# Moving the late layer-norm statistics from VectorE to ScalarE in an adaLN block with attention and a mixture of experts

## The edit

The sums and sums of squares of a late normalisation move to ScalarE, as activations with accumulated outputs (Identity with scale -1/C, then Square with the negative mean as bias), placed after the first and second copies of the step's turned probabilities. GpSimd computes the root in two operations. VectorE applies with `(x - mean) * a` and `* rstd + b`, two operations for each of two tiles. VectorE's k=0 is now applied for sequence `it + 2` where k=1 stood, and k=1 of `it + 2` at the end of the step; `keep_x1` moves to place 4, ahead of `load_late`, which stays there.

```diff
--- before.py
+++ after.py
@@ -708,8 +708,6 @@
             load_late(LATE_RING + 1)
             for it in range(NIT):
                 l, s = it // B, it % B
-                if it + 2 < B:
-                    keep_x1(it + 2)
                 if it - 1 in PIECES:
                     store_piece(it - 1)
                 if it in PIECES:
@@ -733,6 +731,8 @@
                         turn_halves(it + 1, range(N_QK1))
                     if p == 3 and it % HB == HB - 1 and it > HB:
                         begin(it // HB)
+                    if p == 4 and it + 2 < B:
+                        keep_x1(it + 2)
                     if p == 4 and it + 2 + LATE_RING < B:
                         load_late(it + 2 + LATE_RING)
                     if p == 6 and it == HB:
@@ -1140,6 +1140,31 @@
                 A.copy(x[:, ST * b:ST * b + ST, :].rearrange("p a b -> p (a b)"),
                        psum[:, [0, 1, 6, 7][b % 4], 0:S]).then_inc(sem("yt_copied"), 1)
 
+            def norm_statistics(s, k):
+
+                src = late_x[:, s % LATE_RING] if k else x[:, seq_tiles(s), :]
+                if k:
+                    act.wait_ge(sem("x1_ready"), s + 1)
+                    at_least(act, "x_started", s)
+                else:
+                    at_least(act, "x1_ready", s)
+                    if s < LATE:
+                        act.wait_ge(sem("yt_copied"), s + 1)
+                    else:
+                        t_was_read(act, ("late", (s - LATE) // 2))
+                for t in range(ST):
+                    ins = A.activation(norm_junk[:, k, t, :], src[:, t, :], ACT.Identity, scale=-1.0 / C,
+                                       accum_out=norm_mean[:, k, t:t + 1])
+                ins.then_inc(sem("norm_mean"), 1)
+                act.wait_ge(sem("norm_mean"), 2 * s + k + 1)
+                for t in range(ST):
+                    ins = A.activation(norm_junk[:, k, t, :], src[:, t, :], ACT.Square, bias=norm_mean[:, k, t:t + 1],
+                                       accum_out=norm_var[:, k, t:t + 1])
+                ins.then_inc(sem("norm_var"), 1)
+
+            for s, k in ((0, 0), (0, 1), (1, 0)):
+                norm_statistics(s, k)
+
             def copy_late(k):
 
                 t_is_full(act, ("late", k))
@@ -1318,6 +1343,8 @@
                 place_end(it, 4)
                 if now:
                     copy_probs(it, 0)
+                if it + 2 < B:
+                    norm_statistics(it + 2, 1)
                 if old:
                     copy_logits(it - 1)
                 place(it, 5)
@@ -1330,6 +1357,8 @@
                     share_out(it - 1)
                 if now:
                     copy_probs(it, 1)
+                if it + 3 < B:
+                    norm_statistics(it + 3, 0)
                 if old:
                     copy_ranks(it - 1)
                 if now:
@@ -1366,7 +1395,10 @@
             def norm_root(s, k):
 
                 pool.wait_ge(sem("norm_var"), 2 * s + k + 1)
-                G.tensor_tensor(norm_rstd[:, k, :], norm_var[:, k, :], minus_half[:, 0:ST], ALU.pow) \
+                G.tensor_scalar(norm_rstd[:, k, :], norm_var[:, k, :], 1.0 / C, EPS, ALU.mult, ALU.add) \
+                    .then_inc(sem("norm_safe"), 1)
+                pool.wait_ge(sem("norm_safe"), 2 * s + k + 1)
+                G.tensor_tensor(norm_rstd[:, k, :], norm_rstd[:, k, :], minus_half[:, 0:ST], ALU.pow) \
                     .then_inc(sem("norm_root"), 1)
 
             norm_root(0, 0)
@@ -1443,14 +1475,12 @@
                 now, coming, old = 0 <= it < NIT, it + 1 < NIT, it >= 1
                 if old:
                     normalise(it - 1, 3, (2, 4))
-                if it + 2 < B:
-                    norm_root(it + 2, 1)
                 if it >= 2:
                     scatter(it - 2)
                 if coming:
                     root(it + 1)
-                if now and it + 3 < B:
-                    norm_root(it + 3, 0)
+                if now and it + 2 < B:
+                    norm_root(it + 2, 0)
                 if now:
                     normalise(it, 0)
                 if old:
@@ -1462,10 +1492,10 @@
                     gather(it + 2)
                 if coming:
                     rope_adds(it + 1, range(N_QK1))
-                if it == -1:
-                    norm_root(it + 3, 0)
                 if now:
                     normalise(it, 2)
+                if it + 2 < B:
+                    norm_root(it + 2, 1)
                 if B <= it + 2 < NIT and (it + 2) % HB == 0:
                     gather(it + 2)
                 if now:
@@ -1668,22 +1698,6 @@
             synthesise(low1[0], 0, syn[0], S // 2, syn[0])
             V.memset(done_flags[:, 3:4], 0.0).then_inc(sem("syn_ready"), 1)
 
-            def norm_statistics(s, k):
-
-                xs = x[:, seq_tiles(s), :]
-                src = late_x[:, s % LATE_RING] if k else xs
-                if k == 0 and s < LATE:
-                    dve.wait_ge(sem("yt_copied"), s + 1)
-                if k == 0 and s >= LATE:
-                    t_was_read(dve, ("late", (s - LATE) // 2))
-                step(V.tensor_reduce(norm_mean[:, k, :], src, AX, ALU.add))
-                step(V.tensor_scalar(norm_mean[:, k, :], norm_mean[:, k, :], 1.0 / C, None, ALU.mult))
-                step(V.tensor_tensor(xs, src, per_row(norm_mean[:, k, :]), ALU.subtract))
-                for t in range(ST):
-                    ins = V.tensor_tensor_reduce(norm_junk[:, k, t, :], xs[:, t, :], xs[:, t, :], 1.0 / C, EPS,
-                                                 ALU.mult, ALU.add, norm_var[:, k, t:t + 1])
-                ins.then_inc(sem("norm_var"), 1)
-
             def norm_apply(s, k):
 
                 xs = x[:, seq_tiles(s), :]
@@ -1691,11 +1705,14 @@
                 if k == 0:
                     dve.wait_ge(sem(f"late_in{s % LATE_RING}"), 32 * (s // LATE_RING + 1))
                 dve.wait_ge(sem("norm_root"), 2 * s + k + 1)
+                src = late_x[:, s % LATE_RING] if k else xs
                 for t in range(ST):
-                    ins = V.scalar_tensor_tensor(xs[:, t, :], xs[:, t, :], norm_rstd[:, k, t:t + 1], coeff[:, 2 * k, :],
-                                                 ALU.mult, ALU.mult)
+                    ins = V.scalar_tensor_tensor(xs[:, t, :], src[:, t, :], norm_mean[:, k, t:t + 1], coeff[:, 2 * k, :],
+                                                 ALU.add, ALU.mult)
                 step(ins)
-                ins = V.tensor_tensor(xs, xs, coeff[:, 2 * k + 1:2 * k + 2, :].broadcast_to([P, ST, C]), ALU.add)
+                for t in range(ST):
+                    ins = V.scalar_tensor_tensor(xs[:, t, :], xs[:, t, :], norm_rstd[:, k, t:t + 1],
+                                                 coeff[:, 2 * k + 1, :], ALU.mult, ALU.add)
                 if k == 0:
                     step(ins)
                     xr = late_x[:, s % LATE_RING]
@@ -1705,7 +1722,6 @@
                     ins.then_inc(sem("x_started"), 1)
 
             for s, k in ((0, 0), (0, 1), (1, 0)):
-                norm_statistics(s, k)
                 norm_apply(s, k)
 
             def second_half(it):
@@ -1904,21 +1920,17 @@
                 if old:
                     copy_o(it - 1, 2)
                     invert(it - 1, 3, (2, 4))
-                if it + 2 < B:
-                    norm_statistics(it + 2, 1)
                 if coming and it + 1 >= B:
                     combine(it + 1)
                 place(it, 1)
                 if now:
                     mask_and_max(it, 1)
-                if now and it + 3 < B:
-                    norm_statistics(it + 3, 0)
                 if old:
                     copy_o(it - 1, 3)
                 if now:
                     invert(it, 0)
-                if it + 2 < B:
-                    norm_apply(it + 2, 1)
+                if now and it + 2 < B:
+                    norm_apply(it + 2, 0)
                 if now:
                     second_half(it)
                 if now and it % HB == HB - 1:
@@ -1933,8 +1945,6 @@
                 if now:
                     mask_and_max(it, 2)
                     invert(it, 1)
-                if now and it + 3 < B:
-                    norm_apply(it + 3, 0)
                 place(it, 3)
                 if coming:
                     rope(it + 1, range(N_QK1))
@@ -1955,9 +1965,9 @@
                 if old:
                     route(it - 1)
                 place(it, 7)
+                if it + 2 < B:
+                    norm_apply(it + 2, 1)
                 if it == -1:
-                    norm_statistics(it + 3, 0)
-                    norm_apply(it + 3, 0)
                     second_half(it)
 
             def finish(s):
```

## What the kernel has to compute

```python
mod = (silu(c) @ wmod).reshape(16, 6, 1, 128)            # sa, ca, ga, sb, cb, gb
h = layernorm(x) * (1 + ca) + sa                          # x is (16, 256, 128)
x = x + ga * wavelet_linear_attention(h)                  # ends in layer_norm(h + low) * gamma + beta
h = layernorm(x) * (1 + cb) + sb
x = x + gb * ffn(h)
# ffn: 4 layers of causal attention (16 heads of 64, 4 kv heads, rotary) and
# top-2 of 8 experts (128 -> 256 -> 128), each behind a root-mean-square norm
def layernorm(x): return (x - mean(x)) / sqrt(var(x) + 1e-5)
```

## Baseline

| what | value |
|---|---|
| median of 3 runs | 3035.41 us (3033.15 to 3038.66) |
| the profiled execution | 3035.97 us, span 3033.7 us |
| busy over the span | PE 85%, DVE 78%, ACT 65%, POOL 63% |
| 250 to 300 us, of 50 us | PE 40.59, DVE 39.71, ACT 34.96, POOL 34.49 |
| 600 to 650 us, of 50 us (with expert work) | PE 45.70, DVE 41.74, ACT 35.38, POOL 28.28 |
| the statistics on DVE, 32 normalisations (L1679, L1680, L1681, L1683 and its accumulator reads) | 12.9 + 10.8 + 20.7 + 21.7 + 5.1 us |
| the applying on DVE (L1695, L1698, L1702) | 27.4 + 28.5 + 19.4 us |
| ScalarE's read of an accumulated output (L1179) | 191 ns each |

### Profiler output for the unedited kernel

How to read it: one execution, slowest core, us unless ns; L and a number is a source line. 1 busy time by engine, 2 the same in 40 slices (tenths; PEclk the granted TensorE clock), 3 DMA queues, 4 the chain that set the end, 5 groups by cost and what they waited for, 6 DMA issues and landing times.

```text
span 3033.7 us, 66157 instructions
## 1 busy us (share of the span) xinstructions
PE 2584.5 (85%) x20342; PEld 2066.0 (68%) x20342; DVE 2374.6 (78%) x8495; ACT 1958.1 (65%) x6799; POOL 1897.1 (63%) x1829
## 2 busy tenths in 40 slices
PE   2377878889899998999799988999799989999772
PEld 2256656677677776777677777777578867777561
DVE  8887788888678876888688877888788877888554
ACT  2056666667677776777677776777577767677520
POOL 1146666555767776777667776676667676666344
PEclk7578899999999998999899999999899999999875
DMA  9612223576276644665366625553455516553584
GB/s 354 244 41 88 88 87 106 183 226 217 102 242 204 213 143 144 213 217 188 120 217 208 219 97 179 167 187 127 139 188 183 177 59 196 177 185 107 201 285 121
DMA packets 295867, 518.78 MB, mean 171 GB/s; under 512 B 40736, under 2 KB 166224, under 8 KB 295136
## 3 DMA queue, kind: packets, MB, share of 16 engines
q1 hardware_dynamic: 279136, 480.97, 47.5%
q0 software_dynamic: 16384, 33.59, 3.5%
HBM read 323.79 MB, written 106.73 MB: 142 GB/s over the span
## 4 chain that ended last, share of the span: by engine, by line
PE 55%; DVE 17%; POOL 11%; ACT 6%; DMA 6%; issue 3%; SPq 2%; POOLq 0%; DVEq 0%; ACTq 0%
PE psum L858 10%; PE psum L832 9%; PE psum L938 6%; PE psum L879 6%; DMA arena<-arena 5%; POOL arena L1439 4%; POOL arena L1423 4%; PE psum L988 3%; PE psum L881 2%; ACT arena L1156 2%; DVE arena L1740 2%; PE psum L990 2%; PE psum L989 2%; PE psum L918 2%; PE psum L1014 2%
## 5 line engine op out<-in xcount | busy, mean ns | idle before, releaser
L1423 POOL TENSOR_TENSOR arena<-arena 128x512 f32<-128x512 f32 (+2 forms) x640 | 773.1, 1228 | 254.7 <-DVE arena L1768 253.9
L1156 ACT ACTIVATE arena<-arena 128x128 f32<-128x128 f32 (+1 forms) x2048 | 902.1, 447 | 27.0 <-DVE arena L1761 27.0
L1165 ACT COPY arena<-psum 128x512 f32<-128x512 f32 x768 | 432.6, 589 | 378.4 <-PE psum L858 377.2
L858 PE MATMUL psum<-arena 128*128 128x128 f32 x3072 | 470.1, 289 | 109.7 <-POOL arena L1423 94.3
L1439 POOL TENSOR_TENSOR arena<-arena 128x512 f32<-128x512 f32 x320 | 402.6, 1283 | 243.4 <-DMA arena<-arena 243.2
L832 PE MATMUL psum<-arena 64*128 64x128 f32 (+1 forms) x4096 | 481.7, 360 | 52.2 <-DVE arena L1778 28.2
L858 PEld LDWEIGHTS psum<-arena 128*128 128x128 f32 x3072 | 359.8, 148 | 207.6 <-POOL arena L1423 125.6
L1740 DVE TENSOR_TENSOR arena<-psum,arena 128x512 f32<-128x512 f32 x640 | 399.2, 682 | 45.6 <-PE psum L920 44.5
L1761 DVE CUSTOM_DVE_ANT_0 arena<-psum,arena 128x256 f32<-128x256 f32 x1024 | 429.3, 419 | 0.0
L1156 ACT ACTIVATION_READ_ACCUMULATOR arena<-arena 128x1 f32 x2048 | 391.6, 191 | 0.0
L832 PEld LDWEIGHTS psum<-arena 64*128 64x128 f32 x4096 | 305.5, 196 | 117.6 <-issue 57.4
(11 more groups left out here) (207 smaller groups left out, 5580.8 us busy)
## 6 DMA issues: line engine op xcount, KB each, us to landing
gu<-gu_kept SPq DMA_DIRECT2D x320, 512.0 KB
wd<-wd_kept SPq DMA_DIRECT2D x320, 256.0 KB
arena<-arena SPq DMA_DIRECT2D x128, 384.0 KB
arena<-arena SPq DMA_DIRECT2D x128, 256.0 KB
arena<-rows_in SPq DMA_DIRECT2D x320, 64.0 KB
rows_out<-arena SPq DMA_DIRECT2D x320, 64.0 KB
rows_in<-arena SPq DMA_DIRECT2D x34, 512.0 KB, 7.6
rows_out<-arena SPq DMA_DIRECT2D x34, 512.0 KB, 13.9
```

The lines of the kernel that those rows point to most:

```text
L858: mm = T.transpose(psum[:, t_bank(key), j * P:(j + 1) * P], probs[:, q, head, tile * P:(tile + 1) * P], ident)
L1156: ins = A.activation(a, a, ACT.Exp, bias=negmax[:, q, k:k + 1], scale=-1.0, accum_out=rowsum[:, q, k:k + 1])
L1165: A.copy(turned[:, 4 * P * i:4 * P * (i + 1)], psum[:, t_bank(key), :]).then_inc(sem("t_free"), 1)
L1423: ins = G.tensor_tensor(pr, pr, r[:, :, t:t + 1].broadcast_to([P, b - a, P * (t + 1)]), ALU.mult)
```

## Forecast, written ahead of the run

No engine is full in the first steps; the path runs through VectorE, the swapping DMA, GpSimd and TensorE. Terms 12 + 12 - 9 - 4 = +11 us gave 3046 us, range 3012 to 3076 us.

## Timing with the edit

New time over old: 1.0163, so slower.

The changed kernel takes 3083.13 us (median of 4 runs, 3078.61 to 3086.5) against 3034.28 us before: a ratio of 1.0163, 95% interval 1.0137 to 1.0188, or 49 us more. The forecast was 3046 us, at most 3076 us.

What follows compares the result with a forecast made beforehand.

Steps and rivals of the forecast that it cites:

- The held swap in steps 0 to 7: SyncE's queue: second swap waits behind the ring load, TensorE's transposes about 4.7 us late; net loss 12 us in all.
- 4 us for the start: Start and end of the first step: balance within a few us, perhaps minus 4 us.
- The held fetches in steps 8 to 10: SyncE's queue: fetches of expert rows and weights are held too, costing 4 us a step, 12 us.
- The gain from taking work off VectorE: VectorE: k=0 off the path, about 4.5 us of statistics gone in each of 14 steps; worth 3 to 5 us a step.
- 9 us of pure gain in steps 11 to 13: Steps that no longer load a ring slot: gain 3 us each, 9 us.
- ScalarE's added work: ScalarE: eight activations a step, about 4 us with reads, ahead of exponentials and the ranks' copy; 1 to 2 us on the path.
- The other side: Held swap hides behind TensorE's work, VectorE's 3 us a step stays saved, near 3008 us; chance of faster 0.26.

## Afterwards

### Why the prediction was wrong in size and right in direction

The main cause of the 49 us (ratio 1.0163) is one semaphore wait in SyncE's in-order queue. The load of the next ring slot waits until k=1 of an earlier sequence has been applied. The change puts that applying at the very end of VectorE's step but leaves the load at place 4, ahead of the second partition swap and the expert fetches. The queue stood at that wait for 104.5 us between 200 and 660 us, a stretch in which it did not stand there at all before, and what stood behind it went out late: in one early step the swap left 6.0 us after its source was ready, and in step 9 the queue stood for 16.8 us and the swap left 11.1 us later in its step than before. With the load alone moved to the end of SyncE's step the changed kernel took 3036.78 us against 3042.32 us of the kernel before (ratio 0.9987, 0.9970 to 1.0004). With the late applying alone put into the kernel before, and nothing moved to ScalarE, the loss was there in full (3099.7 us, ratio 1.0169).

- **The held swap in steps 0 to 7** was forecast with its path: load at the end of VectorE's step, swap behind it, then additions, then the division, 4.7 us late, and a net loss of 12 us. The path is what the trace shows: swap out at 276.42 behind the load at 275.57, additions at 281.23, division at 283.67. The net is near too: taking a fixed point in each step of GpSimd's program as its mark, the delay against the kernel before was +12.7 us at the mark of step 8, where the forecast had 12 - 4 = 8 us, with its 4 us for the start. With only steps 8 to 10 freed of the hold, 0.67% or some 20 us stayed. But this nearness is in part luck, as two terms were too large and offset each other. With the hold left in steps 0 to 7 alone the mark of step 8 was 15.2 us late, with every load last 11.0 us early: the hold cost (15.2 + 11.0) / 8 = 3.3 us a step, not 4.7, and all else in the change gave 11.0 / 8 = 1.4 us a step, where 3 to 5 less 1 to 2 had been forecast. These are marks of one profiled execution each; two executions with the same code in these steps differed by 2.5 us.
- **The held fetches in steps 8 to 10** were forecast at 4 us a step, 12 us. This is the step that failed: they measured 9.8, 10.5 and 13.6 us, together 33.8 us, and freeing these steps brought back about 29 us. The forecast priced the hold as one more late DMA. But two things went late in turn: TensorE stood 8.90 us for expert rows, and the swap, queued behind those fetches, left at 611.21 us, 35.4 us into its step and not 24.3 us as before. GpSimd stood 11.47 us for it, its additions, division, four scatters and two roots slid behind it, and VectorE had to wait for the second root before the next k=0. The hold itself was 16.8 us (587.6 to 604.4).
- **The gain from taking work off VectorE** was forecast at 3 to 5 us a step, with 9 us of pure gain in steps 11 to 13. This step failed as well. VectorE did lose 51.7 us of busy time, but steps 11 to 13 gave nothing: from step 11 to step 14 the delay rose by 2.8 us, from 46.5 to 49.3 us, which is 11.8 us from the forecast. With every load last and the statistics on ScalarE these three steps even lost 6.0 us (13.3 to 7.3 us early), with them on VectorE 1.9 us; the cause of that stays open. With the hold removed, moving statistics and k=0 was worth about 11 us up to step 11 in the traces (13.3 against 1.9 us early), some 1 us a step, and nothing resolved in the time (ratios 0.9987 and 0.9999). Applying k=0 stood on the chain ahead of the rotary products, but what was freed mostly became waiting: in that pair of runs, from 200 to 450 us, VectorE was busy 22.1 us less (180.26 against 202.40 us), the kernel got some 7 us further (the mark of step 7 at 455.3 against 462.8 us), and VectorE waited 33.7 us for TensorE's new scores, against 8.1 us.
- **ScalarE's added work** was forecast at 1 to 2 us a step on the path. It is 47.3 us of busy time in all. Of the eight activations a step, taken at 0.30 us each, the four with a bias from SBUF took 394 ns each and the others 305 ns. The run with the load last shows that the added work costs no more than it frees; what it costs by itself no run shows.
- **The other side**, a hold hidden behind TensorE's work and a time near 3008 us, did not come: from 200 to 450 us TensorE waited 41.5 us for GpSimd's divisions, against 26.1 us in the kernel before. The 3008 us does not follow from its terms either: 3 us a step over 14 steps is 42 us, which gives about 2993 us.

Summed as measured from the step marks: -3.8 us at step 2, +16.5 to step 8, +33.8 to step 11, +4.2 to step 16, then level within a few us: 50.7 us, against 49 us in the time. Of the 39.7 us between this and the forecast's 11 us, 21.8 us lie in the hold of steps 8 to 10, 11.8 us in steps 11 to 13, and the rest in steps 0 to 7 (4.7 us) and behind step 14 (1.4 us).

### What to carry to other kernels

When the consumer of a ring buffer moves later in its engine's program, look up every DMA whose wait is released by it, and what stands behind that DMA in its queue; the load should move with it, behind everything that is needed sooner. Moving it cost nothing here and was worth the whole 1.6%. The wait itself may stay: with the load last the queue still stood 31.0 us at it, with nothing urgent behind. Price such a hold by the time from where the DMA stands to where its release now comes (here up to 17 us), and follow each transfer behind it to its reader. Held transfers leave one after another: in step 9 the swap left 611.21 - 604.37 = 6.8 us after the load, with the expert fetches in between.

### What the runs showed that was not expected

How long VectorE's late operations take depends on GpSimd as much as on their size. Between 220 and 700 us in the changed kernel, two operations of the same form and size (VectorE, 128 x 128, both inputs in SBUF), by groups:

```profile
L1710 DVE SCALAR_TENSOR_TENSOR arena<-arena 128x128 f32<-128x128 f32 x40 | 36.0, 939 | 4.1 <-POOL arena L1401 4.1
L1714 DVE SCALAR_TENSOR_TENSOR arena<-arena 128x128 f32<-128x128 f32 x40 | 12.3, 349 | 0.7
```

L1710 is the first operation of applying, L1714 the second, each done for two tiles. For k=0 the first is released by GpSimd's root, and GpSimd starts its next softmax division at once:

```profile
629.77 2.96 POOL L1455 TENSOR_TENSOR arena<-arena 128x512 f32<-128x512 f32 x2
```

The pair of L1710 that started at 629.91 took 2.98 us, to the end of the division. All ten such pairs for k=0 in this stretch took 2.96 to 3.00 us. The ten for k=1, where GpSimd stood idle, took 0.61 or 0.62 us. That is about (939 - 349) ns for each of 40 operations or 23.6 us of VectorE's time in all. It is not new with the change: the kernel before met it in its applying too (L1698 and L1702 took 2.0 and 1.9 us in one step, 0.4 and 1.2 us in another), and over the whole span all applying took 75.3 us before and 54.8 + 19.7 + 6.8 = 81.3 us after. The Trainium skill, in "SBUF — State Buffer", section "🔬 SBUF: two separate sides", says that a VectorE operation with two SBUF inputs and a GpSimd operation that reads SBUF take turns at a shared port pair, each holding it for its whole instruction. The trace agrees in this place, with 2.98 us beside 2.96 us, and 0.61 us with GpSimd idle.
